# Routing of a two-layer mixture-of-experts kernel: lane one-hots by 32 single compares, row marks on ScalarE, slot table in quarters

## The edit

The lane number is kept as float32 and not bfloat16. The lane one-hots are built by 32 compares of 128 columns, each with one number per partition, in place of one compare of 4096 columns with a broadcast operand. The marks with the row's number are written by ScalarE, between two blocks of the shared expert, in place of VectorE. The one-hots are signalled in four quarters, and TensorE's 32 products wait for a quarter at a time.

```diff
+GROUP_PARTS = 4
-        lane = sb("lane", [P, PAIRS], BF16); slot_of = sb("slot_of", [P, PAIRS], BF16)
+        lane = sb("lane", [P, PAIRS]); slot_of = sb("slot_of", [P, PAIRS], BF16)
-        onehot_set = layers("onehot_set", 1); table_ps = layers("table_ps", 1)
+        slots_set = layers("slots_set", 1); marks_set = layers("marks_set", 1); onehot_set = layers("onehot_set", GROUP_PARTS); table_ps = layers("table_ps", 1)
...
                 def table():
-                    pe.wait_ge(*onehot_set[l].at(1))
+                    pe.wait_ge(*marks_set[l].at(1))
                     for g in range(PAIRS):
+                        if g % (PAIRS // GROUP_PARTS) == 0:
+                            pe.wait_ge(*onehot_set[l].at(g // (PAIRS // GROUP_PARTS) + 1))
                         last = mm_(ps[:, 1, 0:2 * ROUTED], lane_oh[:, g, :], marks[:, g, :, :].rearrange("p c s -> p (c s)"),
                                    start=(g == 0), stop=(g == PAIRS - 1))
...
                 shared_silu(l, 1)
+                act.wait_ge(*slots_set[l].at(1))
+                A(marks[:, :, 1, :], slot_oh, ACT.Copy, scale=row_no[:, 0:1]).then_inc(marks_set[l].sem, 1)
                 shared_silu(l, 2, (0, 1) if l else range(HB))
...
-                    by_lane, by_slot = [P, PAIRS, P], [P, PAIRS, ROUTED]
-                    link(V.tensor_tensor(slot_oh, slot_of[:, :].unsqueeze(2).to_broadcast(by_slot),
-                                         count_up[:, 0:ROUTED].unsqueeze(1).to_broadcast(by_slot), ALU.is_equal))
+                    by_slot = [P, PAIRS, ROUTED]
+                    V.tensor_tensor(slot_oh, slot_of[:, :].unsqueeze(2).to_broadcast(by_slot),
+                                    count_up[:, 0:ROUTED].unsqueeze(1).to_broadcast(by_slot), ALU.is_equal).then_inc(slots_set[l].sem, 1)
+                    dve.wait_ge(*slots_set[l].at(1))
                     V.tensor_tensor(marks[:, :, 0, :], slot_oh, group_no[:, :].unsqueeze(2).to_broadcast(by_slot), ALU.mult)
-                    V.tensor_scalar(marks[:, :, 1, :], slot_oh, row_no[:, 0:1], None, ALU.mult)
-                    V.tensor_tensor(lane_oh, lane[:, :].unsqueeze(2).to_broadcast(by_lane),
-                                    count_up[:, :].unsqueeze(1).to_broadcast(by_lane), ALU.is_equal).then_inc(onehot_set[l].sem, 1)
+                    for g in range(PAIRS):
+                        hot = V.tensor_scalar(lane_oh[:, g, :], count_up[:, :], lane[:, g:g + 1], None, ALU.is_equal)
+                        if (g + 1) % (PAIRS // GROUP_PARTS) == 0:
+                            hot.then_inc(onehot_set[l].sem, 1)
```

## The computation

```python
logits = x @ w_router
top_w, top_i = jax.lax.top_k(softmax(logits), 2)
out = sum over e of w_full[:, e:e+1] * ((silu(x @ w_gate[e]) * (x @ w_up[e])) @ w_down[e])
out = out + (silu(x @ ws_gate) * (x @ ws_up)) @ ws_down      # the shared expert
```

## Baseline

| what | value |
|---|---|
| time, median of 3 runs | 729.77 us (729.01 to 730.99) |
| the profiled execution: time, span | 730.07 us, 728.3 us |
| mean granted TensorE clock | 0.946 |
| busy share: PE, DVE, ACT, POOL | 79%, 57%, 48%, 53% |
| chain that ended last: PE, DVE, ACT, issue, POOL | 43%, 27%, 11%, 11%, 3% |

### Its profile

One profiled execution on the slowest core, in us unless ns is written; L12 is line 12 of the kernel. 1 busy time (PEld: TensorE's weight loads), 2 busy tenths in 40 slices (PEclk: granted clock), 3 DMA queues, 4 the chain that ended last, 5 costly groups with the idle time before them and its releaser, 6 DMA issues.

```text
span 728.3 us, 8641 instructions
## 1 busy us (share of the span) xinstructions
PE 578.7 (79%) x2522; PEld 341.7 (47%) x2522; DVE 416.2 (57%) x716; ACT 346.4 (48%) x619; POOL 387.4 (53%) x303
## 2 busy tenths in 40 slices
PE   6888778887888839769867976666687999999982
PEld 3666455555567314214323422222354666666642
DVE  2444770100012789999989989999586333232245
ACT  3433344434353385964884695343232444343433
POOL 1011326566653216795796788576456465655342
PEclk9999999999999769999999999989998999999997
DMA  4504001111113933444343344333001111111031
GB/s 115 168 24 160 15 11 48 35 44 40 40 40 108 389 133 144 142 143 152 117 157 127 134 138 153 134 129 116 12 4 25 30 40 35 37 39 37 21 115 58
DMA packets 35147, 65.77 MB, mean 90 GB/s; under 512 B 6111, under 2 KB 23207, under 8 KB 34464
## 3 DMA queue, kind: packets, MB, share of 16 engines
q1 hardware_dynamic: 29824, 51.19, 20.9%
q0 software_dynamic: 4992, 9.32, 5.0%
q10 hardware_dynamic: 288, 4.72, 1.7%
HBM read 57.60 MB, written 8.52 MB: 91 GB/s over the span
## 4 chain that ended last, share of the span: by engine, by line
PE 43%; DVE 27%; ACT 11%; issue 11%; POOL 3%; DMA 2%; another core or an unknown queue 2%; SPq 0%; DVEq 0%; POOLq 0%; ACTq 0%
PE ps L587 10%; DVE wide L1352 9%; PE ps L604 8%; PE ps L589 5%; PE ps L596 4%; DVE w L1352 4%; DVE ps L1345 3%; PE ps L649 3%; ACT work L968 3%; PE ps L704 3%; ACT rows L968 2%; DVE work L1189 1%; PE ps L581 1%; PE ps L679 1%
## 5 line engine op out<-in xcount | busy, mean ns | idle before, releaser
L1521 POOL DMA_INDIRECT rows<-xn_rows,source x78 | 76.0, 974 | 45.9 <-issue 22.9
L1352 DVE TENSOR_TENSOR_SCAN wide<-work,ps 128x1024 f32<-128x1024 f32 x43 | 98.2, 2284 | 1.3
L704 PE MATMUL ps<-wide,ident 128*128 128x512 f32 x128 | 71.3, 685 | 26.3 <-POOL wide L1494 26.3
L1225 DVE COPY xT<-ps 128x128 f32<-128x128 f32 x78 | 22.6, 291 | 114.1 <-PE ps L581 53.9
L1345 DVE TENSOR_TENSOR ps<-ps,w 128x1024 f32<-128x1024 f32 x64 | 78.9, 1233 | 9.9 <-DMA w<-bc_rows 3.1
L704 PE MATMUL ps<-w,ident 128*128 128x512 f32 x128 | 62.9, 614 | 26.2 <-POOL w L1494 26.2
L968 ACT ACTIVATE work<-work,a_neg 128x512 f32<-128x512 f32 x86 | 56.8, 711 | 42.0 <-DVE wide L1352 40.6
L1230 DVE TENSOR_TENSOR wide<-wide,ps 128x512 f32<-128x512 f32 x39 | 26.8, 687 | 79.4 <-ACT wide L855 57.8
L1494 POOL TENSOR_TENSOR wide<-wide,w 128x1024 f32<-128x1024 f32 x22 | 51.9, 2357 | 37.2 <-DVE wide L1352 37.1
L1527 POOL DMA_INDIRECT y_choice<-yout,dest x40 | 40.4, 1011 | 45.5 <-ACT yout L773 32.1
L773 ACT ACTIVATE wide<-ps 128x512 f32<-128x512 f32 x94 | 55.9, 594 | 12.2 <-PE ps L596 9.1
(11 more groups left out here) (239 smaller groups left out, 1121.0 us busy)
## 6 DMA issues: line engine op xcount, KB each, us to landing
w<-bc_rows SPq DMA_DIRECT2D x64, 512.0 KB, 3.7
w<-in_w ACTq DMA_DIRECT2D x2, 2304.0 KB, 9.2
w<-y_choice SPq DMA_DIRECT2D x16, 256.0 KB, 3.7
wg<-in_wg SPq DMA_DIRECT2D x1, 2304.0 KB, 12.7
wu<-in_wu SPq DMA_DIRECT2D x1, 2304.0 KB, 17.6
wd<-in_wd SPq DMA_DIRECT2D x1, 2304.0 KB, 22.6
rows<-xn_rows,source POOLq DMA_INDIRECT x78
work<-in_x SPq DMA_DIRECT2D x4, 256.0 KB, 3.3
```

What stands on the lines that cost most here:

```text
L704: last = mm_(bank(6 + h), ident[:, :], hc[j % 4][:, h, :], start=False, stop=(j == NS - 1))
L1352: V.tensor_tensor_scan(st[n % 3].rearrange("p h t -> p (h t)"), dA[n % 3].rearrange("p h t -> p (h t)"), dbu.rearrange("p h t -> p (h t)") ...
L1521: G.indirect_dma_start(out=xin[i % RING][:, :], out_offset=None, in_=xn_rows, in_offset=bass.IndirectOffsetOnAxis(ap=source[:, i:i + 1], a ...
```

## Timing with the edit

About level: a run takes 0.40% more time than it did.

| what | before | after |
|---|---|---|
| median of 42 executions each | 728.89 us (725.10 to 731.58) | 731.53 us (727.94 to 736.62) |
| ratio, with its 95% interval | 1 | 1.0040 (1.0028 to 1.0053) |
| the profiled execution: time, span | 730.07 us, 728.3 us | 733.38 us, 731.6 us |
| mean granted TensorE clock of it | 0.946 | 0.941 |
| VectorE instructions; busy | 716; 416.2 us | 776; 418.4 us |

The change made the kernel slower by 0.40%, about 2.9 us (2.0 to 3.9). It was forecast to be 1.5 us faster, with a range of 726.4 to 730.3 us.

What follows compares the result with a forecast made beforehand. The prediction took VectorE's string of operations in the two routings to set the start of the gathers and slot loop; 729.8 - 1.0 (first layer) - 0.5 (second layer) = 728.3 us, range 726.4 to 730.3.

Steps and rivals of the forecast that it cites:

- the price of one compare: Routing, VectorE: each small compare was taken at 0.10 to 0.12 us, so 32 take 3.2 to 3.8 us, against 4.42 us.
- The first layer was forecast to gain 1.0 us: First layer's routing: one-hots done at 98.8 to 99.4 us, table at 100.84 instead of 101.88 us; gain 1.0 us.
- VectorE's small operations behind the compares would end before the table: First layer: VectorE's small operations between one-hots and table reading, about 1.1 us, end before TensorE's table is done.
- The second layer was forecast to gain 0.5 us: Second layer's routing, where the wide compare took 5.49 us beside GpSimd's products: 0.5 us gained, between 0 and 1.1.
- GpSimd's products would get in between the small compares and hold up VectorE: Second layer: small compares let GpSimd's products in earlier; compares or operations behind them wait; counted within the 0.5 us gain.
- VectorE's string sets the start of the gathers: Both routings: VectorE's row of operations decides when the gathers, and so the slot loop, start; no separate size.
- a saving there reaches the end nearly whole: Both routings: time saved in VectorE's row of operations should shorten the kernel by nearly as much, 1.0 and 0.5 us.
- The other side: Both routings: compares at 0.18 us, 32 take 5.8 us; layers lose about 0.6 and 1.4 us: 731.8 us; slower chance 0.10.

## Afterwards

### Why the prediction was wrong

**The main cause.** The 32 small compares make the kernel slower. Put into the kernel before by themselves, they cost 4.3 us (2.3 to 6.3); the marks on ScalarE by themselves cost and gained nothing measurable (-0.2 us, -2.1 to 1.7); with four wide compares in place of the 32, and marks and quarters kept, the kernel was 0.9 us slower than before (-0.9 to 2.5). That the marks and the quarters save what lies between the compares' 4.3 us and the measured 2.9 (2.0 to 3.9) is not shown: these intervals overlap, and the quarters were not run by themselves.

**The step that failed first was the price of one compare.** The prediction took 0.10 to 0.12 us, from two neighbouring operations of 39 columns, and so 3.2 to 3.8 us for 32. They took 5.29 us, 0.165 each, and the compare of 4096 columns that they replaced took only 4.42. The rows read before already spoke against it. The old row marks were the same kind of operation with a number per partition, 1248 columns in 0.46 us; a straight line from 39 columns in 0.12 us to these gives about 0.145 us for 128 columns and 4.6 us for 32, an estimate that leaves no gain. With the measured 0.165 us of 128 columns the line is 0.131 us for every operation and 0.26 ns for a column. So 32 operations pay about 4.2 us before the first column is compared. The Trainium skill says the like in "VectorE: DVE Perf Modes", section "The TRN2 errata — SBUF-src ops pay a fixed extra latency per instruction": a large tile pays the fixed cost once, small tiles pay it each time. The trace agrees in kind, by its 0.131 us.

**The first layer was forecast to gain 1.0 us and gained nothing.** From the scan that opens the routing (VectorE's running sum over the choices) to the first gather it took 15.6 us before and after. The compares were done 0.4 us later after the scan, not 1.1 to 1.7 earlier. The prediction also held that VectorE's small operations behind the compares would end before the table. They ended behind it: VectorE read the table without a wait, where before it had waited 0.33 us. That wait is what the quarters saved.

**The second layer was forecast to gain 0.5 us and lost 1.1 up to the first gather.** The prediction saw that GpSimd's products would get in between the small compares and hold up VectorE. They did: four compares took 1259 to 1335 ns instead of 245, each beside one product, so that the 32 took 9.52 us instead of the wide one's 5.49. But most of this only moved. Before, the products held up the operations around the wide compare; by an estimate from the traces (what the second layer takes longer than the first, where GpSimd has no products, plus the 0.33 us of waiting that only the first has) the six products cost VectorE 5.5 us before and 6.3 after. The other part of the 1.1 us is the price of the compare again. The Trainium skill has the rule in "SBUF — State Buffer", section "Who interferes with whom": of the two engines the one that issues first has the port pair that they share for its whole instruction, if VectorE's instruction uses that pair, and the other waits. The rows fit it: the last two products took 2.61 and 1.51 us when they started under the wide compare or right behind it, and 1.26 us each among the small ones, where a compare waited instead.

**That VectorE's string sets the start of the gathers was right, and that a saving there reaches the end nearly whole is not shown.** With the compares alone, the time from the scan to the first gather grew by 0.9 us in the first layer and 3.2 us in the second, 4.1 us, and the kernel's time grew by 4.3. That fits, but with the change in the first layer alone the gathers started no later and the kernel was 3.6 us slower.

**What the prediction did not have at all is a change of TensorE's clock.** It reckoned the products at one speed. After the waits for the compares (1.98 us for one quarter, 5.34 us with the compares alone and no quarters) the granted clock stood at the lower level, and the next shared-expert product took 5.44 and 5.35 us instead of 3.81. With the compares alone the table itself ran at that clock, and VectorE waited 1.2 us for it. In the changed kernel the first gathered rows were transposed 25.8 us after the scan instead of 23.5. Part of that came back, since before the change the first products of the slot loop had been the slow ones (2.07 and 1.91 us); the first row sent out of the loop was 0.7 us later by the same measure, 38.3 us instead of 37.6.

**The other side was named with the right mechanism:** a compare of 0.18 us, and 731.8 us. Measured were 0.165 us and 731.53 us. It had been given a chance of one in ten; the mis-sized price is why. That the two times agree so well is partly luck: the sum had 0.6 us of loss in the first layer, which lost nothing up to its gather, and started from 729.8 us, where 42 executions gave 728.9.

**What stays open.** The traces account for about 1 of the 2.9 us. The two profiled executions differ by 3.3 us, and most of that arose at the end of the state-space stage, which the diff does not touch. At 505 us the changed kernel was still 0.55 us ahead, at the scan of the second routing 2.6 us behind. Sixteen products took 3.75 us in it and 2.05 before, four ahead of them 2.88 and 1.98, and the granted clock of 515 to 520 us was 0.57 instead of 1.00. TensorE in the changed kernel, its view by stretches (the clock behind the busy time), and the products before:

```profile
518.90 3.75 PE L682 MATMUL ps<-w_out,w 128*128 128x128 f32 x16 [1.32 <-DVE w L1334]
...
515.00:520.00 5.00, 3.68 (x9) 0.57 0.00 0
...
518.20 2.05 PE L679 MATMUL ps<-w_out,w 128*128 128x128 f32 x16 [1.31 <-DVE w L1327]
```

One trace of each kernel cannot tell whether the change makes such slow stretches more frequent, for single executions of one kernel spread over 6 to 9 us. The mean granted clock of every execution tells more. With the change in the first layer alone it was 0.939, the mean of 12 executions, against 0.945 over 29 of the kernel before beside them (lower by 0.0054, with a 95% interval of 0.0026 to 0.0082); with the change in the second layer alone it was 0.944, as before. By an estimate from the 0.0054 and the two levels of the clock, 8 us more of the span ran at the lower level. So the 3.6 us by which the first layer's change alone was slower (1.7 to 5.6), though its gathers started no later, go with a lower clock; its slot loop began at the lower level in the profiled execution. Why the clock is lower there stays open. A mere delay of the first loop by 0.7 and 1.3 us cost 1.2 and 0.5 us, no clear multiple of the delay, and products added to keep TensorE's clock up were too long for the gaps (14 us slower) and decide nothing.

### What to carry to other kernels

Before one broad operation is split into many small ones, take the fixed cost of a small one from two sizes of the same kind of operation, not from a neighbour that looks cheap: here 32 times 0.131 us, 4.2 us, was nearly as long as the whole broad compare, 4.42 us. Ask also who gets in between the pieces, and count it over the whole string: four of the small compares lost 4.2 us to GpSimd, but by the estimate above its products had cost VectorE 5.5 us already, in the operations around the long compare, and now cost 6.3. If pieces are wanted for overlap, use as few as the consumer needs: with four wide quarters the first layer's gather came 0.7 us earlier than before, and TensorE's next products kept their speed. Where TensorE waits for such a string, look at the clock of its next products and add what they lose.

### What the runs showed of the hardware that was not expected

- A VectorE compare of 128 bfloat16 columns with a number per partition takes 0.165 us in a row of 32 (5.29 us), while its row in the trace lasts 0.245 us; neighbours overlap.
- VectorE and GpSimd took turns instruction by instruction: beside products of 1.26 us four single compares took 1259 to 1335 ns instead of 245.
- After waits of 5.34 us and of 1.98 us for VectorE, TensorE ran its next 32 shared-expert products in 5.35 and 5.44 us; where it waited 1.31 us (four wide compares) they took 3.81. The wait alone does not decide: in the first layer of the kernel with the compares alone it waited 1.91 us, and its table still took 1.35 us, as at the full clock.
